# Sixteen-head graph attention inside a fused layer: scores kept with turned sign, exponentials released tile by tile, and a changed order of the vector queue

**Trace summary.** The page is one execution under the profiler, slowest core; times in us unless marked ns, Lnnn a source line. Parts: engine busy times, 40 slices in busy tenths (PEclk is TensorE's granted clock), DMA queues, the critical chain, the costliest instruction groups (busy, mean ns, idle before and its releaser), DMA issues.

```text
span 1067.4 us, 15085 instructions
## 1 busy us (share of the span) xinstructions
PE 1013.4 (95%) x5227; PEld 869.5 (81%) x5227; DVE 791.1 (74%) x1094; ACT 639.1 (60%) x825; POOL 141.5 (13%) x185
## 2 busy tenths in 40 slices
PE   4999999999999999978989899999999999999988
PEld 3899999987888899867768777787878878787766
DVE  7447878776676868766764688888888888788687
ACT  4356767722322133677873567777777778777582
POOL 2002232320010002242221020000000000000013
PEclk9999999999999999988999899999999999999999
DMA  8552323155656663211103299999999999999986
GB/s 308 161 178 64 114 60 119 60 161 141 176 145 208 172 200 121 102 40 39 41 1 129 76 325 384 387 374 381 365 372 365 379 369 370 377 347 389 332 311 248
DMA packets 140508, 237.33 MB, mean 222 GB/s; under 512 B 6908, under 2 KB 48124, under 8 KB 137892
## 3 DMA queue, kind: packets, MB, share of 16 engines
q1 hardware_dynamic: 135780, 225.91, 62.0%
q0 software_dynamic: 1760, 6.37, 1.5%
q10 hardware_dynamic: 2912, 4.34, 1.1%
HBM read 206.56 MB, written 30.03 MB: 222 GB/s over the span
## 4 chain that ended last, share of the span: by engine, by line
PE 73%; DVE 10%; ACT 7%; issue 4%; DMA 2%; POOL 2%; SPq 1%; ACTq 0%; DVEq 0%; POOLq 0%
PE bank L1298 33%; PE bank L963 5%; PE bank L965 5%; PE bank L964 5%; PE bank L977 4%; PE bank L979 3%; PE bank L978 3%; DVE wlo L1372 2%; DMA raw<-in_wffn 2%; PE bank L1097 2%; PE bank L1285 1%; DVE dense L1635 1%; ACT dense L833 1%; PE bank L1039 1%; PE bank L1180 1%
## 5 line engine op out<-in xcount | busy, mean ns | idle before, releaser
L1672 DVE TENSOR_TENSOR wlo<-raw,whi 128x2048 fp32r<-128x2048 f32 x72 | 164.6, 2288 | 28.7 <-ACT whi L861 28.5
L861 ACT ACTIVATE a_all<-raw 128x2048 fp32r<-128x2048 f32 x72 | 138.1, 1918 | 52.6 <-DMA raw<-in_wffn 29.4
L861 ACT ACTIVATE whi<-raw 128x2048 fp32r<-128x2048 f32 x72 | 138.0, 1916 | 47.8 <-DMA raw<-in_wffn 29.6
L1372 DVE TENSOR_TENSOR wlo<-raw,whi 128x1024 fp32r<-128x1024 f32 (+1 forms) x72 | 121.0, 1685 | 40.4 <-ACT whi L652 39.6
L652 ACT ACTIVATE whi<-raw 128x1024 fp32r<-128x1024 f32 (+1 forms) x72 | 89.0, 1241 | 93.3 <-PE bank L965 47.7
L1672 DVE TENSOR_TENSOR t_all<-raw,a_all 128x2048 fp32r<-128x2048 f32 x36 | 82.5, 2293 | 40.3 <-ACT a_all L861 40.1
L963 PE MATMUL bank<-a_all,whi 128*128 128x384 f32 x320 | 108.6, 339 | 0.0
L965 PE MATMUL bank<-a_all,wlo 128*128 128x384 f32 x320 | 107.1, 335 | 0.0
L964 PE MATMUL bank<-a_all,whi 128*128 128x384 f32 x320 | 107.0, 334 | 0.0
L1298 PE MATMUL bank<-a_all,xg 128*128 128x512 f32 x360 | 105.9, 408 | 0.0
L1298 PE MATMUL bank<-whi,t_all 128*128 128x512 f32 x288 | 100.4, 410 | 0.0
(11 more groups left out here) (277 smaller groups left out, 2101.1 us busy)
## 6 DMA issues: line engine op xcount, KB each, us to landing
raw<-in_wffn SPq DMA_DIRECT2D x144, 512.0 KB
raw<-in_wffn SPq DMA_DIRECT2D x72, 1024.0 KB
raw<-in_wall SPq DMA_DIRECT2D x28, 1024.0 KB
raw<-in_wall SPq DMA_DIRECT2D x32, 512.0 KB
yrows<-zero SPq DMA_DIRECT2D x24, 512.0 KB, 7.0
y_rows<-zero SPq DMA_DIRECT2D x8, 1024.0 KB, 8.6
dense<-yrows SPq DMA_DIRECT2D x8, 512.0 KB, 7.8
y_rows<-dense ACTq DMA_DIRECT2D x16, 256.0 KB, 5.8
```

The lines of the kernel that those rows point to most:

```text
L861: act.activation(hi_ring[u % RAW], raw[:, u % RAW, :], ACT.Copy).then_inc(hi_done, 2)
L1372: dve.tensor_tensor(ring(wlo, k), part(k), ring(whi, k).bitcast(F32), ALU.subtract).then_inc(lo_done, width(k))
L1672: dve.tensor_tensor(lo_ring[u % RAW], raw[:, u % RAW, :], hi_ring[u % RAW].bitcast(F32), ALU.subtract)\
```

**Starting point.**

| what | value |
|---|---|
| median of three executions | 1072.71 us |
| the profiled execution, its own time | 1069.17 us |
| its span, first to last instruction | 1067.4 us |
| around the span (launch and end) | 1.8 us |
| mean granted TensorE clock | 0.984 of full |
| PE, DVE, ACT, POOL busy | 1013.4, 791.1, 639.1, 141.5 us |

**Computes.**

```python
scores = jnp.einsum('hnd,hmd->hnm', q2, k2) * scale + mask[None]
attn = jax.nn.softmax(scores, axis=-1)
out = jnp.einsum('hnm,hmd->hnd', attn, v2)
```

**Patch.** The stored score is the negative of the old one, so the row minimum is minus the old row maximum and serves directly as the exponential's bias; the exponential is taken with an input scale of -1. The turning instruction, its semaphore and DVE's wait on its own third maximum go. Each exponential waits for its own tile's minimum. On ACT the two high copies of the other head now stand behind all three exponentials. On DVE the first two tiles of head h go in front of the low part of head h-2's third block; the third tile stays behind it.

```diff
@@ ACT
-                for t in range(NT):
-                    if t == 2 and 1 <= h <= H:
-
-                        g = h - 1
-                        for m in range(NT - 1):
-                            act.wait_ge(pt_full, NT * g + m + 1)
-                            act.activation(probT[:, 0, m, :], pt_bank[m][:, 0:N], ACT.Copy).then_inc(pt_hi, 1)
-                    if h < H:
-                        if t == 0:
-                            act.wait_ge(neg_ready, h + 1)
-                        act.activation(prob[h % 2][:, t, :], prob[h % 2][:, t, :], ACT.Exp,
+                if h < H:
+                    for t in range(NT):
+                        act.wait_ge(sc_done, NT * h + t + 1)
+                        act.activation(prob[h % 2][:, t, :], prob[h % 2][:, t, :], ACT.Exp, scale=-1.0,
                                        bias=small[:, 64 + 16 * (h % 2) + t:65 + 16 * (h % 2) + t],
                                        accum_out=small[:, 68 + 16 * (h % 2) + t:69 + 16 * (h % 2) + t]).then_inc(exp_done, 1)
+                if 1 <= h <= H:
+
+                    g = h - 1
+                    for t in range(NT - 1):
+                        act.wait_ge(pt_full, NT * g + t + 1)
+                        act.activation(probT[:, 0, t, :], pt_bank[t][:, 0:N], ACT.Copy).then_inc(pt_hi, 1)
@@ DVE
-                if h >= 2:
-                    low_p(h - 2, NT - 1)
-                if h < H:
-
-                    for t in range(NT):
+                for t in range(NT):
+                    if t == NT - 1 and h >= 2:
+                        low_p(h - 2, NT - 1)
+                    if h < H:
                         dve.wait_ge(sc_full, NT * h + t + 1)
                         dve.tensor_tensor_reduce(out=prob[h % 2][:, t, :], in0=sc_bank[t][:, 0:N], in1=mask8[:, t, :],
-                                                 scale=SCALE, scalar=-3e38, op0=ALU.add, op1=ALU.max,
-                                                 accum_out=small[:, s + 8 + t:s + 9 + t]).then_inc(sc_done, 1)
-                    dve.wait_ge(sc_done, NT * h + NT)
-                    dve.tensor_scalar(small[:, s:s + NT], small[:, s + 8:s + 8 + NT], -1.0, None, ALU.mult).then_inc(neg_ready, 1)
+                                                 scale=-SCALE, scalar=3e38, op0=ALU.add, op1=ALU.min,
+                                                 accum_out=small[:, s + t:s + t + 1]).then_inc(sc_done, 1)
```

More of the change, by code:

```diff
@@ L243, in build @@
         mix_done = sem("mix_done")
-        neg_ready = sem("neg_ready")
         exp_done = sem("exp_done")
```

**After the run.** The kernel now needs 1.5% less time.

The changed kernel takes 1057.23 us (median of four executions) against 1072.69 us of the kernel before beside it: 15.5 us less, a ratio of 0.985 with a 95% interval of 0.982 to 0.988. Measured once more on another occasion it took 1058.08 us against 1071.12, a ratio of 0.989 (0.985 to 0.992). The forecast was 1059.0 us, in a range from 1055.0 to 1067.0.

The account below looks back on a forecast made before the run. PE carries 73% of the chain of waits, idling while ACT and DVE wait in a circle. Idle time 8.2 us plus clock 5.5 us makes 13.7, so 1072.71 - 13.7 = 1059.0 us, range 1055.0 to 1067.0.

Parts of the forecast that it names:

- head 1's wait for the scaling: Head 1 waits 0.4 us for the scaling L849; 0.35 us of it was to go.
- heads 4 and 5: Earlier exponentials and scaling in head 4 let head 5's filler start 1.4 us earlier; head 5's low clock left as is.
- head 16, idle: Head 16 waits 1.24 us for the third block behind ACT's scaling; 0.8 us was to go.
- Two tiles first, release by tile: DVE and ACT, head 7: tiles end at 1.6, 2.1 and 3.45 us, exponentials start at 3.2, PE does not wait.
- Sign change: DVE: removing the instruction and its wait is worth 0.1 to 0.5 us a head, counted within the release.
- Copies behind the exponentials: ACT: copies start at 5.0 us instead of 6.1; the third exponential's 0.61 is covered by 1.74 us of idling.
- Heads with a ring piece: Heads 8, 11, 14: with a 2.58 us low part, PE waits 0.3, about 1.2 and 0.3 us.
- The rival in which POOL holds the piece: Heads 8 and 14: POOL's low part goes first for 1.0 us, PE waits 1.3 instead of 0.3; 1061.0 us, chance 0.06.
- The size of PE's work: PE in a head that neither waits nor slows: 6.96 to 7.01 us, taken as 7.0.
- The clock: Heads 9, 12, 15 keep full clock if idle times stay at 1.2 us or less: 5.5 us; rival, it falls anyway, 0.25.
- Does it reach the end?: The experts' first load moves with the heads, some 14 us earlier; rival, gain does not pass: about 1072, chance 0.07.
- The slow minimum: DVE tiles, three a head: 0.55 us each expected; rival at three passes, 1.65 us, gives about 1080, chance 0.05.

Follow-up runs that it names:

- the first experiment: Changed kernel with DVE's third low part again in front of all three minima: 1059.63 us, ratio 0.988 to the kernel before.
- sign alone: Kernel before with only the sign turned (minimum, no sign-change instruction), its DVE order, single release and ACT order kept: 1067.02 us, ratio 0.996.
- low part first: Changed kernel with DVE's third low part in front of all three minima, the same run as the first experiment: 1059.63 us, ratio 0.988.
- mix low part early: Changed kernel with POOL's low part of the mix result put in front of the low part of v in head 4: 1056.42 us, ratio 0.983.

**Why the prediction was right.**

The mechanism was the one predicted: ACT and DVE waited for each other in a circle through the third low part, and the change opens it. That the median lies only 1.8 us from the forecast is partly luck: the heads gave 3.1 us more than was summed in the first profile of the changed kernel and 1.7 more in the second (122.9 us), and on the second occasion the medians differ by 13.0 us instead of 15.5. Term by term, in the first pair of profiles:

| term | forecast | measured |
|---|---|---|
| heads 8 and 14, idle | 1.5 each | 1.8 and 1.9 |
| head 11, idle | 0.45 | 0.65 |
| heads 1, 6, 7, 10, 13, idle | 2.2 | 2.3 |
| head 1's wait for the scaling | 0.35 | 0.35 |
| heads 4 and 5 | 1.4 | 1.95 |
| head 16, idle | 0.8 | 0.6 |
| heads 9, 12, 15 shrink to | 7.0 | 6.80, 6.76, 6.80 |
| heads 1, 6, 7, 10, 13, beyond the idle time | 0 | 1.1 |
| sum over the heads | 13.7 | 16.8 |

- *Two tiles first, release by tile.* Right, and a little early: the second tile ends at 1.9 us into head 7 (2.1 in the prediction), the third at 2.85 (3.45), the exponentials start at 2.7 (3.2). What I did not see is that either would do in a plain head; the prediction priced them as one, so the sum doesn't suffer.
- *Sign change.* Right at 0.1 to 0.5 us a head: alone it brought 0.15 to 0.52 in heads 6, 7, 10 and 13. That is more than half of what these heads gain in all, and heads 8 and 14 gain nothing by it.
- *Copies behind the exponentials.* Right for plain heads. With the copies between them, heads 8 and 14 lose 0.3 each and the end of the loop 0.6, so this part pays a little, where I had only called its cost covered.
- *Heads with a ring piece.* Under-counted: I took the low part's mean of 2.58 us, which held POOL's interference (2.72 in heads 8 and 14 of the kernel before, 2.27 in head 11); DVE came first and took 2.29. The rival in which POOL holds the piece fell in the changed kernel and is what the first experiment shows.
- *Heads 4 and 5.* 1.95 us in the first profile of the changed kernel; with head 5 at 12.16 us, as in the second, it is 0.6. The 1.4 lies between, and I had left the clock of head 5 out of it.
- *The size of PE's work.* The term of the sum that was mis-sized most. I took the 7.0 us of busy time in heads with an idle time as the floor of a head. Unbroken, the same products take 6.8: heads 1, 6, 7, 10 and 13 lost 0.2 us each beyond the idle time that the profile shows, and heads 9, 12 and 15 shrank by 0.2 more than to 7.0, together some 1.7 us. Heads 8 and 14 of the changed kernel, with 0.01 us of idle time, still take 6.97. That the pipeline's emptying and refilling is counted as busy there is my reading; the 0.2 is measured.
- *The clock.* The amount was right (5.5 forecast; 5.5 down to 7.0 and 6.1 down to what was measured), the reason was not. I wrote that idle times up to 1.24 us leave the clock up and those from 1.67 don't. In the runs, 1.83 and 1.86 us left it up (sign alone), while 1.01 brought it down twice (low part first, mix low part early), and 1.01 to 1.08 in the same head 11 left it up in six profiles, two of them of the changed kernel. So the length of one idle time doesn't decide. What does is open; that the kernel before had the same slow heads in both profiles says only that chance may not be all of it. For heads 9 and 15 the gain has a ground, since the idle time in front of them is gone; that head 12's 1.6 us came too is in part luck.
- *Does it reach the end?* Right: the first load for the experts was issued at 562.62 instead of 574.58 (forecast: some 14 us earlier). These 12.0 us are the heads' 16.8 less the 4.8 by which this execution reached them later; the stretch behind the heads stayed the same within 1.4 us.
- *The slow minimum* fell: 553 ns.

**What to carry to other kernels.**

Where two engines' idle times name each other, look for the instruction that sits in an in-order queue ahead of work it has nothing to do with, and move it or release its follower by pieces: in plain heads here either was worth as much as both, while in the heads with a ring piece moving it was needed. Price a stop of the matrix engine at more than the idle time that the profile shows: here it was 0.2 us per stop beside it, and where the clock fell behind it another 1.5 to 3.1 us. And when DVE and POOL become ready within a fraction of a microsecond of each other, see which comes first: a ring piece that began 0.6 us later, behind POOL instead of ahead of it, cost 1 us in each of two heads.

**What the hardware showed that I had not expected.**

- The same idle time (1.82 and 1.83 us in head 8) was followed by a head of 9.85 us in the kernel before and of 6.80 us with the sign turned alone.
- A POOL instruction of 1.02 us took 2.79 us when DVE's ring piece had started 0.38 us ahead of it, and the ring piece took 2.92 us instead of 2.29 when it came 0.25 us behind.
- The kernel before varied from 1067.4 to 1079.4 us over the occasions on which it was measured, so the stretch of the heads, read from the profile, tells more about versions that differ by 2 us. Even it differed by 1.4 us between two profiles of the changed kernel, so heads are best compared one by one, with the granted clock beside them.
